# Raising the busy share under which a planned wait of TensorE gets matmuls of the identity, from 0.62 to 0.85

### What does this kernel compute?

```python
x = x + attn_a(layernorm(x))   # 8 heads, 2 latent kv heads of 32, causal over 2048
x = x + ffn(layernorm(x))      # 256 -> 704 -> 256
x = x + attn_b(layernorm(x))   # 16 heads of 16, one kv head, rotary, causal over 2048
x = x + ffn(layernorm(x))

def fp4_linear(x, w):          # both sides rounded to FP4 in blocks of 16, and back
    return einsum('bsk,nk->bsn', fp4_quant_dequant(x), fp4_quant_dequant(w))
def ffn(x):
    return fp4_linear(silu(fp4_linear(x, w_gate)) * fp4_linear(x, w_up), w_down)
def attention(q, k, v):        # scores in f32, causal mask, softmax over keys
    return softmax(where(causal, q @ k.T * scale, -inf)) @ v
```

### What does the change do?

One constant is raised. The plans of both attention stages use it (`p.keep_warm(WARM, 2600.0)` and `p.keep_warm(WARM)`).

```diff
 SUM_BUFFERS = 2
 WEIGHTS_AFTER = 1
-WARM = 0.62
+WARM = 0.85
```

### What does the profiler show before the change?

One profiled execution on the slowest core, in us unless ns is written; L12 is line 12 of the kernel. 1 busy time (PEld: TensorE's weight loads), 2 busy tenths in 40 slices (PEclk: granted clock), 3 DMA queues, 4 the chain that ended last, 5 costly groups with the idle time before them and its releaser, 6 DMA issues.

```text
span 726.7 us, 13429 instructions; the slowest of 8 cores (715.6 to 726.7 us)
## 1 busy us (share of the span) xinstructions
PE 689.8 (95%) x4220; PEld 398.5 (55%) x4220; DVE 547.6 (75%) x1360; ACT 374.5 (52%) x781; POOL 291.2 (40%) x343
## 2 busy tenths in 40 slices
PE   8998999999999999999899989999979998999987
PEld 4555555544454454544677777877634233345675
DVE  2367899989999887710299999997898997754583
ACT  3342445624546465598244454547314654777731
POOL 5231028555746687789534444444221000001131
PEclk9898799999999999999999999999989999999999
DMA  8591040031000000000030000000010000000000
GB/s 241 130 223 52 1 104 18 2 80 38 4 1 17 3 2 16 2 16 1 9 77 4 2 1 1 0 2 1 1 30 1 1 2 1 1 1 3 1 16 14
DMA packets 20189, 20.37 MB, mean 28 GB/s; under 512 B 7034, under 2 KB 15228, under 8 KB 20092
## 3 DMA queue, kind: packets, MB, share of 16 engines
q1 hardware_dynamic: 18876, 17.17, 9.6%
q0 software_dynamic: 768, 1.57, 0.9%
q10 hardware_dynamic: 480, 0.79, 0.5%
HBM read 10.24 MB, written 0.59 MB: 15 GB/s over the span
## 4 chain that ended last, share of the span: by engine, by line
PE 37%; DVE 8%; issue 3%; ACT 2%; POOL 1%; DMA 0%; POOLq 0%; ACTq 0%; SPq 0%; DVEq 0%
PE rotary_ps_slot L1745 6%; PE rotary_ps_out L1706 4%; PE rotary_ps_scores L1688 4%; PE rotary_ps_slot L1662 4%; PE rotary_ps_scores L1745 3%; PE rotary_ps_slot L1762 3%; PE rotary_ps_scores L1762 2%; DVE rotary_piece_max L2055 2%; PE rotary_ps_slot L1721 1%; DVE rotary_h_work L2128 1%; PE rotary_ps_slot L1725 1%; DVE rotary_ps_slot L2057 1%; PE rotary_ps_scores L1721 1%; PE rotary_ps_slot L1754 1%; ACT rotary_probs L1817 1%
## 5 line engine op out<-in xcount | busy, mean ns | idle before, releaser
L1210 ACT ACTIVATE latent_probs<-latent_ps_scores 128x512 f32<-128x512 f32 (+1 forms) x320 | 150.6, 540 | 116.1 <-PE latent_ps_scores L1070 61.1
L1295 POOL TENSOR_TENSOR latent_both<-latent_probs 128x512 f32<-128x512 f32 (+2 forms) x144 | 156.5, 1112 | 76.4 <-ACT latent_probs L1210 50.4
L1355 DVE TENSOR_REDUCE latent_piece_max<-latent_ps_slot 128x1 f32<-128x512 f32 x192 | 119.8, 681 | 14.7 <-PE latent_ps_slot L1024 14.3
L1024 PE MATMUL latent_ps_slot<-latent_k_stack,latent_q_stack 96*128 96x512 f32 (+3 forms) x320 | 123.2, 431 | 3.9 <-DVE latent_piece_max L1355 2.9
L1070 PE MATMUL latent_ps_scores<-latent_q_stack,latent_k_stack 98*128 98x512 f32 (+1 forms) x320 | 111.9, 400 | 0.1
L1817 ACT ACTIVATE rotary_probs<-rotary_ps_scores 128x512 f32<-128x512 f32 (+3 forms) x160 | 73.5, 546 | 40.5 <-PE rotary_ps_scores L1688 25.9
L1024 PEld LDWEIGHTS latent_ps_slot<-latent_k_stack,latent_q_stack 96*128 96x128 f32 x320 | 58.4, 195 | 50.5 <-DVE latent_piece_max L1355 25.8
L1070 PEld LDWEIGHTS latent_ps_scores<-latent_q_stack,latent_k_stack 98*128 98x128 f32 x320 | 61.1, 195 | 30.4 <-ACT latent_probs L1210 18.2
L1094 PE MATMUL latent_ps_out<-latent_probs,latent_v_tiles 128*32 128x512 f32 (+3 forms) x640 | 68.4, 545 | 0.5 <-ACT latent_probs L1210 0.5
L1359 DVE CUSTOM_DVE_ANT_0 latent_ps_slot<-latent_ps_slot,future_q 128x128 f32<-128x128 f32 (+3 forms) x128 | 59.6, 516 | 9.3 <-PE latent_ps_slot L1024 9.0
L2055 DVE TENSOR_REDUCE rotary_piece_max<-rotary_ps_slot 128x1 f32<-128x512 f32 x96 | 59.0, 679 | 4.3 <-PE rotary_ps_slot L1662 4.2
(11 more groups left out here) (261 smaller groups left out, 1209.1 us busy)
## 6 DMA issues: line engine op xcount, KB each, us to landing
latent_q_stack<-w_gate_up_T_high SPq DMA_DIRECT2D x28, 128.0 KB, 2.5
x_tok<-in_x SPq DMA_DIRECT2D x4, 512.0 KB, 9.8
latent_q_stack<-w_gate_up_T_low SPq DMA_DIRECT2D x14, 128.0 KB, 2.4
latent_inverse_all<-latent_inverse SPq DMA_DIRECT2D x28, 64.0 KB, 2.2
latent_k_stack<-latent_k_part POOLq DMA_DIRECT2D x24, 64.0 KB, 2.7
raw_gu<-in_w_gu SPq DMA_DIRECT2D x1, 1408.0 KB, 9.3
latent_probs<-in_wqT_a SPq DMA_DIRECT2D x1, 1024.0 KB, 9.2
latent_probs<-in_wo_a SPq DMA_DIRECT2D x1, 1024.0 KB, 9.9
```

Source lines behind the costliest of these rows:

```text
L1024: nc.tensor.matmul(out[:, 0:w], stacks.q[0:MROW, u % att.ring, row * P:(row + 1) * P], stacks.k[0:MROW, g % att.kv_groups, c * CH:c * CH + ...
L1210: nc.scalar.activation(probs[:, s % att.probs_slots, bank, off:], ps_s[number % SCORE_BANKS][:, off:], ACT.Exp, scale=att.scale).then_inc( ...
L1295: nc.gpsimd.tensor_tensor(both[:, a % SUM_BUFFERS, bank, off:], probs[:, 2 * pair % att.probs_slots, bank, off:], probs[:, (2 * pair + 1) ...
L1355: nc.vector.reduce_max(piece_max[:, u, row, c:c + 1], scored, AX_X).then_inc(slot_read, 1)
```

### How fast was the old version?

| what | value |
|---|---|
| timed runs | median 748.59 us of 3 (729.66 to 749.51) |
| profiled execution | 728.49 us |
| span of its slowest core (core 1) | 726.7 us, the cores 715.6 to 726.7 us |
| granted TensorE clock, mean by core | 0.976 to 0.995 |
| TensorE matmul (PE) | 689.8 us busy, 95% of the span |
| VectorE (DVE) | 547.6 us, 75% |
| ScalarE (ACT) | 374.5 us, 52% |
| GpSimd (POOL) | 291.2 us, 40% |

### What was predicted before the run?

TensorE, 95% busy, was taken to bound the kernel; 6 us given back by the clock and 6 us paid for added matmuls cancel to within a few us, giving 729 us, range 720 to 749 us.

### Did it help?

The edit saved 0.58% of the run time.

| | before | after |
|---|---|---|
| timed runs, median | 730.6 us (21 runs) | 726.04 us (21 runs) |
| ratio after to before | | 0.9942, interval 0.9923 to 0.9961 |
| profiled execution / span of its slowest core | 728.49 / 726.7 us (core 1) | 726.04 / 724.1 us (core 5) |
| spans of the eight cores | 715.6 to 726.7 us | 712.4 to 724.1 us |
| granted clock by core | 0.976 to 0.995 | 0.981 to 0.995 |

The kernel is 0.6% faster, a small but certain gain.

The account below looks back on a forecast made before the run.

Parts of the forecast that it names:

- What the clock gives back: Four 30 us stretches at reduced clock: at most 12.6 us of full-speed time to regain, about half expected, 6 us.
- Why only about half of it: 60 to 90 us is already packed with matmuls; in two other stretches VectorE is busy 24.81 and 26.99 of 30 us.
- four stretches: Four 30 us stretches with granted clock 0.77, 0.94, 0.93 and 0.94; deficits of 6.9 + 1.8 + 2.1 + 1.8 = 12.6 us.
- The price: About 100 added matmuls of 0.22 us, 22 us of TensorE; a quarter to a third delays ready work: 6 us.
- The share that the prediction named: A quarter to a third of the added matmuls' TensorE time counted as delays of work that was ready.
- The rival, half of 200 matmuls ahead of ready work: Planned waits mostly not there: 22 us paid against 6 us given back, about 745 us; slower by over 2%: 0.11.

### Why was the prediction right, and where its steps missed?

The prediction was 729 us, no change beyond a few us, as a sum of 6 us given back by the clock and 6 us paid for added matmuls of the identity (fills). The time fell by 0.6% (ratio 0.9942), about 4 us. The main cause is the clock: TensorE ran at 1.2 in place of 2.4 GHz for less of the time, and the work so lost, (1 less the granted clock) times the span, fell from 13.3 us a core (means of 44 executions of before) to 8.5 us (15 of after), at almost no price. With the added fills kept in place but cut from 512 to 8 columns, the loss was 12.5 us and the ratio 0.9977: the clock's gain was gone, and about 60% of the gain in time. The 0.2% that stayed is open.

- **What the clock gives back: right in size.** Expected 6 us of 12.6; measured 4.8 us less loss, of 13.3. The Trainium skill, "TensorE: Matmul & The Clock Gate", Part 1, says that the throttled clock is the default and that activity releases it. This case agrees: with all fills left out 37.2 us a core were lost and the kernel took 742 us, 1.9% more.
- **Why only about half of it: not for the reasons given.** The first was that the stretch from 60 to 90 us is already packed with matmuls. It did keep its low clock on the slowest core, 0.77 before and after, and on four of eight cores half clock still began at 64 to 66 us, on six before; but core 2 of the same execution ran there at 1.00 and got more matmuls through, so the packing is not what held the clock down. The second was that VectorE, nearly as busy, would not follow a faster TensorE. Where a core got its full clock back it did follow: on core 7 from 98 to 112 us, with a granted clock of 0.76 before and 1.00 after, TensorE went from 46 to 79 matmuls and VectorE, busy for 12.84 of the 14 us before, from 37 to 42 instructions. Over the cores of after each us lost costs 0.94 us of span. From 540 to 570 us the clock stayed at 0.93 on the slowest core, so what VectorE would do there was not seen.
- **Where it comes from: not seen.** The prediction summed four stretches over both attention stages. The 17 fills added to the latent stage gave 0.9955 alone; the 32 of the rotary stage gave 0.9987, with 1 inside the interval.
- **The price: the step that failed.** The prediction estimated 100 added matmuls, 22 us, of which a quarter to a third would delay ready work, 6 us. It was 49, 10.8 us, and they cost 0.3 us (1.2 us against the kernel in which they have 8 columns), because most of them stood in waits that were really there: TensorE's idle time on the slowest core fell from 36.9 to 27.3 us. Ahead of one projection of the keys, where TensorE had been idle for 0.79 us, the plan put four fills, and the projection started 1.39 us behind the transposes in place of 1.38. The share that the prediction named came about only with a fill too many: with each added fill issued twice, 30% of the second ones' time appeared in the span, and the ratio was 0.9983.
- **The rival, half of 200 matmuls ahead of ready work:** neither the number nor the share came about.

A price of 6 us that was 0.3, and a gain of 6 us that was 0.94 x 4.8 = 4.5: the time came out 3 us under the forecast (726.04 against 729 us). That it lies inside the range of 720 to 749 us does not speak for the price: with no price at all the prediction's own sum would have been 723 us, inside as well.

### What carries over to other kernels?

Matmuls of the identity in TensorE's waits paid here as long as they ended before the wait did: 49 of them in planned waits cost 0.3 to 1.2 us, and the next 49 at the same places cost 3.2 us. Where they stand decides what they give: the 17 in the latent stage carried the gain, the 32 in the rotary stage gave nothing that can be told from noise. Before such fills are counted as a cost, count them from the plan and compare their length with the idle time ahead of the job that they precede. Judge a change of this kind over all cores of several runs, by the work lost to the clock: in one execution of one program the cores differed by 12 us, and the slowest of them sets the time.

### What did the runs show of the hardware?

- The same program on eight cores of one chip gets different clocks at the same place, from one core to the next: in the one profile of after, from 60 to 82 us, core 2 ran at 1.00 with 149 matmuls, core 7 at 0.69 with 86. Their spans were 712.4 and 722.0 us.
- Behind the same wait the clock fell on one core and not on another of the same execution: on core 7 of after TensorE was idle for 1.87 us until 65.82 us and then ran at half clock; on core 2 it was idle at the same job for 1.87 us, until 62.46 us, and kept 1.00. What tells the two apart was not tested.
- With each added fill issued twice, the four cores of one die showed a level between half and full clock for about 3.7 us, beginning between 364.6 and 368.1 us of their spans. Core 4, granted clock third from the end:

```profile
340.00:364.60 24.60, 22.27 (x167) 14.54 (x168) 6.65 (x22) 8.83 (x23) 14.13 (x23) 1.00 0.06 14
364.60:368.20 3.60, 3.60 (x15) 2.48 (x15) 2.87 (x7) 0.96 (x2) 1.95 (x3) 0.81 0.53 145
368.20:390.00 21.80, 21.64 (x120) 17.57 (x119) 20.80 (x57) 11.29 (x22) 8.96 (x16) 1.00 0.24 35
```

Neither the profile of before nor that of after has this level. The Trainium skill, "TensorE: Matmul & The Clock Gate", Part 1 (the peak-current limiter), tells of a clock of 13/16 for a whole die once three of its cores run dense matmuls, held while the load lasts. The level agrees, 0.81; in this profile it was not held: TensorE is 97% busy on all eight cores, and the stretches beside it are at 1.00.
